# The first layer norm of a state-space, attention and codebook kernel: mean in closed form, deviation applied behind the first products

### What does this kernel compute?

```python
# x: (32, 64, 64, 2); h below: (32, 64, 1024), that is 64 tokens of 1024 features for each image
def tok(A_abslog, A_phase, C, L=1024):
    A = exp(A_abslog + 1j * A_phase); dtA = log(A)
    Cc = (C[..., 0] + 1j * C[..., 1]) * (A - 1.0) / dtA
    K = exp(dtA[:, :, None] * arange(L))              # powers of A, one for each feature
    return 2.0 * einsum('chn,hnl->chl', Cc, K).real
def layernorm(x): return (x - mean(x)) / sqrt(var(x) + 1e-5)
h = tok(...)
h = h + attention(layernorm(h), wq, wk, wv, wo)       # rotary, 32 heads, causal softmax
h = h + ffn(layernorm(h), qweight, lut4, bias)        # 4-bit codebook weights of 1024 x 1024
```

### What does the change do?

- The mean over a token's features is computed from a closed form of the geometric sum (`mean_inputs`, `means`): a trigonometric power A^1024 minus 1, times the input over A's logarithm, summed by one matmul. Its negative is added to the mix's accumulation in PSUM by one fp16 matmul per chunk (`centre`). So `x_high` and `x_low` are taken straight from the mix's banks; the means go back into the residual later, on GpSimd (`add_means`).
- The deviation is no longer applied to x. Squares are summed by VectorE (`sum_squares`) and TensorE, and the factor goes in as the scale of the q, k and v products (`turn_scale`, `value_scale`). A common power-free factor (`level`) is computed from the input's absolute sum and put in for range.
- In the mix each pair of matmuls with 64 columns becomes four with 32 columns, whose outputs go to PSUM partitions 0 to 63 and 64 to 127 by turns.
- `grow_input` goes in three steps, two of them between the mix's parts; the product of turns for the input powers and some of the norms are on GpSimd. The low half of the lookup table reads PSUM in place of SBUF.
- Weight pieces 4 to 7 have places of their own (`early`). Product 0 does its two high terms over all k first, then the low one. `match_first`, `match_plane(1)` and the last diagonals stand one product later.

```diff
-                for h in range(first, stop):
-                    o = MIX[c % 2][h // 8][0:HW, h % 8 * 64:(h % 8 + 1) * 64]
-                    nc.tensor.matmul(o, tab, w1[:, c, h].rearrange("p r i -> p (r i)"), start=True, stop=False)
-                    last = nc.tensor.matmul(o, tab, w2[c][:, h].rearrange("p r i -> p (r i)"), start=False, stop=True)
+                    for m, w in enumerate((w1[:, c, h], w2[c][:, h])):
+                        for b in range(2):
+                            nc.tensor.matmul(mix_bank(c)[b * HW:(b + 1) * HW, h * 32:(h + 1) * 32], tab,
+                                             w[:, b * J:(b + 1) * J].rearrange("p r i -> p (r i)"), start=(h == 0 and m == 0), stop=False)
+            def means():
+                pe.wait_ge(S["mean_in_ready"], 1)
+                nc.tensor.matmul(mean_bank, ones[:, :], mean_in.rearrange("p t i -> p (t i)"), start=True, stop=True).then_inc(S["mean_pe"], 1)
+            def centre(c):
+                pe.wait_ge(S["mean_ready"], 1)
+                nc.tensor.matmul(mix_bank(c)[:, :], pick[:, :], mean_rows[0:2 * 32, hs(c)].unsqueeze(2).broadcast_to([2 * 32, HC, J, IMAGES]),
+                                 start=False, stop=True).then_inc(S["mixed"], 1)
...
+            def token_variances():
+                pe.wait_ge(S["squares_ordered"], 1)
+                pe.wait_ge(S["x_lo"], 2)
...
+                if n == 0:
+                    for k in range(J):
+                        if k % 2 == 0:
+                            pe.wait_ge(S["w_hi"], 4 * u + k // 2 + 1)
+                        matmuls(k, HIGH_PAIRS, k == 0, False)
+                    for k in range(J):
+                        if k % 2 == 0:
+                            wait_low(pe, 4 * u + k // 2)
+                        matmuls(k, LOW_PAIRS, False, k == J - 1)
...
+            for part in range(len(MIX_PARTS)):
+                mix(part)
+                if part == 2:
+                    means()
+                if part == 4:
+                    centre(0)
+                    centre(1)
+                if part == 5:
+                    centre(2)
+            centre(3)
+            product(0)
+            for n in range(1, 8):
+                product(n, lambda k: token_variances() if (n, k) == VARIANCES_AT else None)
...
             def take_mix(c):
-                for half in range(2):
-                    for o in DIAGONALS_AT[2 * c + half]:
-                        diagonal(o)
-                    act.wait_ge(S["mixed"], 2 * c + half + 1)
...
+                act.wait_ge(S["mixed"], c + 1)
+                A_(x_chunk(0, c), in_chunk(c), ACT.Copy)
+                A_(resid_chunk(c), mix_bank(c)[:, :].rearrange("p (h x) -> p x h", x=J * IMAGES), ACT.Copy, scale=level[:, 0:1]).then_inc(S["mix_copied"], 1)
...
+            def x_low(c):
+                dve.wait_ge(S["mix_copied"], c + 1)
+                V.tensor_tensor(x_chunk(1, c), in_chunk(c), x_chunk(0, c), ALU.subtract).then_inc(S["x_lo"], 1)
+            def sum_squares(g):
+                dve.wait_ge(S["squared"], 2 * g + 2)
+                V.reduce_sum(square_sums[:, g], square[:, g].rearrange("p j i h -> p i h j"), AX.X).then_inc(S["square_summed"], 1)
+            def deviations():
+                dve.wait_ge(S["std_ready"], 1)
+                V.reciprocal(rstd_at[:, :], rstd_at[:, :]).then_inc(S["rstd_ready"], 1)
...
-            for g in range(2):
-                normalise(g, 0)
-                for part in range(1, PARTS):
-                    normalise(g, part)
...
+            mix_inputs(1)
+            grow_input(1)
+            mix_inputs(2)
+            lut_low()
+            grow_input(2)
+            mean_inputs()
+            mix_inputs(3)
+            mix_inputs(4)
+            mean_low()
+            for part in range(5, 8):
+                mix_inputs(part)
+            x_low(0)
+            x_low(1)
+            sum_squares(0)
+            x_low(2)
+            piece_lo(0)
+            piece_lo(1)
+            x_low(3)
+            sum_squares(1)
+            for m in EARLY:
+                piece_lo(m)
+            deviations()
...
+            def add_means(t):
+                Gp.tensor_tensor(resid[:, :, tile_cols(t)], resid[:, :, tile_cols(t)],
+                                 mean_all[:, tile_cols(t)].unsqueeze(1).broadcast_to([P, J, P]), ALU.add).then_inc(S["mean_added"], 1)
```

More of the change, by code:

```diff
@@ L223, in build @@
         w2_first = M1(F32, 2, HC, R, IMAGES)
+        early = wf_region[:, WF_WORDS // 2:WF_WORDS].rearrange("p (m w) -> p m w", m=len(EARLY))
         w1 = weights[:, 2].rearrange("p s j o -> p (s j o)").bitcast(F32).rearrange("p (c h r i) -> p c h r i", c=CHUNKS, h=HC, r=R)
@@ L244, in build @@
         cg2 = cg[:, 1]
[L245 to L250, removed]
+        t_2, f_mean = (A(F32, T) for _ in range(2))
+        mean_trig, mean_norm = (A(F32, 2, T) for _ in range(2))
+        mean_in = A(F32, T, IMAGES)
+        mean_rows = A(F16, T, IMAGES)
+        square_sums, square_images = A(F32, 2, IMAGES, PAIR), A(F32, IMAGES, 2, PAIR)
+        square = turns_at[:, 0:2 * J * P].rearrange("p (g j i h) -> p g j i h", g=2, j=J, i=IMAGES)
         B = carver(work, WORK)
@@ L334, in rotary @@
         def rotary(part, g):
-            return const[:, C_ROT.start + 2 * part + g:C_ROT.start + 2 * part + g + 1]
+            return turn_scale[:, g, part:part + 1]
         def qk_dst(n, s):
@@ L379, in pair_of, with mix_bank, in_chunk, x_chunk @@
             return v.rearrange("p j (i h) -> p j i h", h=T)[:, :, :, g * PAIR:(g + 1) * PAIR]
[L381 to L389, removed]
+        def mix_bank(c):
+            return (SC[0], SC[1], G[1], D[1])[c]
+        def in_chunk(c):
+            return mix_bank(c)[:, :].rearrange("p (h j i) -> p j i h", j=J, i=IMAGES)
+        def x_chunk(s, c):
+            return x_pair(s, c // 2)[:, :, :, c % 2 * HC:(c % 2 + 1) * HC]
+        def staged(m):
+            return early[:, (m - EARLY.start + 2) % len(EARLY)] if m in EARLY else stage[:, m % STAGES]
+        def wait_piece(engine, m):
+            if m in EARLY:
+                engine.wait_ge(S[f"w_early_{m - EARLY.start}"], 16)
+            else:
+                engine.wait_ge(S[f"w_loaded_{m % STAGES}"], 16 * (m // STAGES + (m < EARLY.start)))
+        def unit_free(u):
+            return 2 * u + 2
         def tile_cols(t):
@@ L436, in order_x @@
             s, low = at // 2, at % 2
+            for m in EARLY[0:2]:
+                wait_low(nc.gpsimd, m)
             for g in range(2):
@@ L449, in load_piece @@
             def load_piece(m):
[L450 to L453, removed]
+                if m in EARLY[2:]:
+                    sp.wait_ge(S["mixed"], 2)
+                elif m >= 2 * STAGES:
+                    wait_low(sp, m - STAGES if m - STAGES not in EARLY else m - 2 * STAGES)
+                landed = f"w_early_{m - EARLY.start}" if m in EARLY else f"w_loaded_{m % STAGES}"
+                sp.dma_start(staged(m), a["w_pieces"][m]).then_inc(S[landed], 16)
+            for m in range(STAGES + 2):
                 load_piece(m)
@@ L457, in _ @@
             sp.dma_start(top_words[:, :, :], a["top_words"]).then_inc(S["top_loaded"], 16)
-            for m in range(STAGES, PIECES):
+            for m in range(STAGES + 2, PIECES):
                 load_piece(m)
@@ L502, in _ @@
+            def token_variances():
+                pe.wait_ge(S["squares_ordered"], 1)
+                pe.wait_ge(S["x_lo"], 2)
+                for n in range(4):
+                    sums = (square_sums[:, n] if n < 2 else square_images[:, pair2(n - 2)]).rearrange("p a b h -> p (a b h)" if n >= 2 else "p a h -> p (a h)")
+                    last = nc.tensor.matmul(variances[:, n:n + 1], sums, ones[:, 0:1], start=(n == 0), stop=(n == 3))
+                last.then_inc(S["sum_pe"], 1)
             pe.wait_ge(S["ready_consts"], 1)
+            pe.wait_ge(S["input_summed"], 1)
@@ L503, in _ @@
+            nc.tensor.matmul(level_bank, ones[:, :], level_sum[:, :], start=True, stop=True).then_inc(S["level_pe"], 1)
+            pe.wait_ge(S["lifted"], 1)
             pe.wait_ge(S["grown"], 1)
@@ L508, in _ @@
             warm(WARM_UP[2], SC[1])
[L509 to L512, removed]
             def codebook_step(d):
@@ L538, in product, with matmuls @@
                 steps = list(steps_of(n))
+                def matmuls(k, pairs, first, stop):
+                    for m, (xp, wp) in enumerate(pairs):
+                        x = x_t[:, xp, k] if n < 8 else x_images(xp, k)
+                        last = nc.tensor.matmul(G[n % 2][:, :], x[:, tile * P:(tile + 1) * P], weights[:, u % SLOTS, wp, k],
+                                                start=(first and m == 0), stop=(stop and m == len(pairs) - 1))
+                    if stop:
+                        last.then_inc(S["prod_pe"], 1)
+                if n == 0:
+                    for k in range(J):
+                        if k % 2 == 0:
```

(30 more changed lines are left out.)

393 lines of the change are left out of this document (205 added, 188 removed).

### Where does the old version spend its time?

How to read it: one execution, slowest core, us unless ns; L and a number is a source line. 1 busy time by engine, 2 the same in 40 slices (tenths; PEclk the granted TensorE clock), 3 DMA queues, 4 the chain that set the end, 5 groups by cost and what they waited for, 6 DMA issues and landing times.

```text
span 202.4 us, 6150 instructions; the slowest of 8 cores (199.9 to 202.4 us)
## 1 busy us (share of the span) xinstructions
PE 172.4 (85%) x2580; PEld 130.1 (64%) x2580; DVE 154.4 (76%) x287; ACT 146.1 (72%) x296; POOL 123.4 (61%) x101
## 2 busy tenths in 40 slices
PE   0039599888998799699996999998799899899995
PEld 0039599763444446365562465448699899899995
DVE  3999999997949895966967797998938678566311
ACT  6999999749959599799884978976786445416400
POOL 0039999499888899998880466780565093372000
PEclk9999999999999999999999999999999999999999
DMA  6999400136197363643533366430000000000311
GB/s 81 289 304 337 158 5 3 40 126 206 46 299 201 124 208 106 209 121 119 183 107 104 104 185 190 150 107 3 3 3 3 5 0 5 3 3 0 107 55 52
DMA packets 7835, 22.02 MB, mean 109 GB/s; under 512 B 896, under 2 KB 3456, under 8 KB 7680
## 3 DMA queue, kind: packets, MB, share of 16 engines
q1 hardware_dynamic: 7808, 21.64, 35.1%
HBM read 20.59 MB, written 1.05 MB: 107 GB/s over the span
## 4 chain that ended last, share of the span: by engine, by line
DVE 32%; PE 23%; ACT 23%; issue 10%; DMA 6%; POOL 5%; DVEq 0%
PE bank L713 11%; ACT s_weights L751 5%; PE bank L637 5%; ACT s_stage L754 5%; DMA s_stage<-in_w_pieces 5%; DVE s_words L1119 4%; DVE s_wf_region L1134 4%; PE bank L526 3%; POOL s_work L1436 3%; DVE s_wf_region L1091 3%; ACT s_wf_region L838 2%; DVE bank L1084 2%; ACT s_coef L761 2%; POOL s_weights L1418 2%; DVE s_weights L1110 2%
## 5 line engine op out<-in xcount | busy, mean ns | idle before, releaser
L1418 POOL TENSOR_TENSOR s_weights<-s_stage,s_weights 128x1024 f16<-128x1024 f32 x25 | 58.3, 2336 | 19.4 <-ACT s_stage L754 19.3
L547 PE MATMUL bank<-s_weights,s_x_t 128*128 128x512 f16 x192 | 47.7, 379 | 1.6 <-DVE s_x_t L1168 1.5
L1134 DVE CAST_PREDICATED s_wf_region<-s_top_mask,bank 128x256 f16<-128x256 uint8 x64 | 24.7, 418 | 17.3 <-ACT s_wf_region L838 16.5
L751 ACT ACTIVATE s_weights<-s_stage 128x1024 f16<-128x1024 f32 x32 | 33.3, 1057 | 4.3 <-DMA s_stage<-in_w_pieces 4.3
L838 ACT ACTIVATE s_wf_region<-bank 128x256 f16<-128x256 f32 x64 | 22.7, 396 | 17.4 <-PE bank L526 17.1
L526 PEld LDWEIGHTS bank<-s_coef,s_words 128*128 128x128 fp8e4 x512 | 21.5, 98 | 16.0 <-DVE s_wf_region L1134 7.4
L526 PE MATMUL bank<-s_coef,s_words 128*128 128x64 f16 x512 | 24.9, 193 | 6.2 <-DVE s_wf_region L1134 4.8
L547 PEld LDWEIGHTS bank<-s_weights,s_x_t 128*128 128x128 f16 x192 | 16.6, 98 | 16.5 <-DVE s_x_t L1168 2.2
L754 ACT ACTIVATE s_stage<-s_stage 128x1024 f32<-128x1024 f32 x25 | 26.4, 1057 | 0.0
L637 PE MATMUL bank<-s_work,s_weights 128*128 128x128 f16 x384 | 26.0, 219 | 0.0
L713 PE MATMUL bank<-s_x_t,s_wf_region 128*128 128x128 f16 x384 | 22.6, 219 | 0.6 <-DVE s_resid L1302 0.6
(11 more groups left out here) (140 smaller groups left out, 338.6 us busy)
## 6 DMA issues: line engine op xcount, KB each, us to landing
s_stage<-in_w_pieces SPq DMA_DIRECT2D x32, 512.0 KB, 4.2
s_words<-in_plane_words SPq DMA_DIRECT2D x1, 3072.0 KB, 18.1
out_h<-s_resid SPq DMA_DIRECT2D x7, 128.0 KB, 1.9
s_work<-in_c_t SPq DMA_DIRECT2D x1, 256.0 KB, 5.2
s_top_words<-in_top_words SPq DMA_DIRECT2D x1, 132.5 KB, 17.7
out_h<-s_resid SPq DMA_DIRECT2D x2, 64.0 KB, 1.5
s_const<-in_c_float SPq DMA_DIRECT2D x1, 111.0 KB, 3.6
s_work<-in_front SPq DMA_DIRECT2D x1, 82.0 KB, 2.4
```

The lines of the kernel that those rows point to most:

```text
L547: last = nc.tensor.matmul(G[n % 2][:, :], x[:, tile * P:(tile + 1) * P], weights[:, u % SLOTS, wp, k], start=(k == 0 and m == 0), stop=(k ...
L751: hi = A_(weights[:, u % SLOTS, 0, 2 * q:2 * q + 2].rearrange("p k o -> p (k o)"), stage[:, m % STAGES], ACT.Copy, scale=WS)
L1134: V.copy_predicated(wf[:, :, j, blk * P:(blk + 1) * P], top_bytes[:, j % MASKS, blk * P:(blk + 1) * P].unsqueeze(1).broadcast_to([P, 2, P] ...
L1418: Gp.tensor_tensor(w[:, 1], stage[:, m % STAGES], w[:, 0], ALU.subtract).then_inc(S["w_lo_pool"], 1)
```

### How long did it take before?

| | us |
|---|---|
| median of 3 runs | 203.76 (203.43 to 204.66) |
| span of the profiled execution, slowest core | 202.4 |
| spans of the eight cores in it | 199.9 to 202.4 |
| TensorE, VectorE, ScalarE, GpSimd busy in it | 172.4, 154.4, 146.1, 123.4 |

### Faster or slower?

Slower: a run takes 3.0% more time than it did.

| | before | after |
|---|---|---|
| median, us | 204.21 (203.43 to 204.79, 4 runs) | 211.56 (210.3 to 213.13, 4 runs) |
| profiled execution, its own time and the longest span, us | span 202.4 | 210.3, span 208.5 |
| spans of the eight cores, us | 199.9 to 202.4 | 200.2 to 208.5 |

The ratio is 1.0303, with an interval of 1.026 to 1.0345: the kernel became slower by 3%. Two of the four runs after (212.78 and 213.13 us) were of the kind in which the cores of one die take over 1% longer than the other's, so the ratio is that of the other two, 210.30 and 210.34 us.

What follows compares the result with a forecast made beforehand. It took VectorE's part loop, then TensorE's mix, then the first norm to bound the kernel where the change acts. Product 2 starting 4.5 us sooner gave 203.8 - 4.5, about 199.3 us, between 194.5 and 206.5.

Steps and rivals of the forecast that it cites:

- the mix stays at 15 to 19 us: TensorE's mix, 256 matmuls of 32 columns: 15 to 19 us if time falls with columns or partition halves overlap.
- The centring and normalising passes go, and product 0 follows the mix directly: Behind the mix: the mean needs only products and one matmul during it, so product 0 starts about 5 us sooner.
- The lookup's low half becomes short: On VectorE ahead of the mix: the 2.30 us SBUF form of this table step becomes a short operation.
- The mix starts 2 us sooner: On TensorE: the mix was expected to begin 2 us earlier, with the lookup's low half on VectorE ahead of it shortened.
- A floor near 100 ns for each short matmul, as the strongest way to the other side: TensorE's mix: 256 matmuls take 26 us, product 2 starts 3 us later, kernel about 207 us; slower by over 1%: 0.21.
- the 39.5 forecast: End of the mix on TensorE, expected near 39.5 us, against near 38.7 us before the change.
- Product 2 starts 4.5 us sooner: Behind the first rotation, held up by VectorE's pieces, sums and factors: start near 51.5 us instead of 55.94.
- The later steps carry most of the gain to the end: After product 2: early places for pieces 4 to 7 and later codebook steps keep most of 4.5 us to the end.

### Why was the prediction wrong?

It forecast 199.3 us (194.5 to 206.5), with 0.21 for slower; 211.56 was measured, against 204.21 before, a ratio of 1.0303.

**The main cause: TensorE lost half of its clock for 20.5 to 23.9 us on most cores.** The granted clock falls from 1.00 to 0.50 (2.4 to 1.2 GHz) near 30 us, right behind a pause of TensorE, and comes back only when the changed mix is over and the first product's long matmuls run. The six cores that lost it in the profiled execution took 205.5 to 208.5 us, the two that kept it through the mix 200.2 and 200.3. With the pause filled by two dummy matmuls, and the warm-up made of fewer instructions, no core of 40 had a mean clock below 0.97, and the kernel took 204.95 us (ratio to the kernel before 1.0059 in place of 1.0303): about 2.4 of the 3.0% are the clock.

**The step that failed** is "the mix stays at 15 to 19 us": the prediction asked of the mix only whether short matmuls keep a floor, took every duration at the full clock, and had no term for the clock. On the core that ended last the mix ran from 21.5 to 49.5 us, 28 us, where a core that kept its clock took 19 and the kernel before 16, and product 0 started 5 us later than before rather than 5 sooner. Three pieces make the loss:
- *The pause.* The change gives TensorE more instructions (2,812 matmul records for 2,580) and puts a growth step and the mean's inputs on VectorE ahead of the mix's fourth part. On each core TensorE stops for 0.8 to 2.1 us with nothing to wait for, ending 2.2 to 2.4 us after a packet of instructions starts to arrive; then the fourth part is ready only at 29.5 us. With the stop removed by a shorter warm-up, VectorE's 1.35 us alone still brought the clock down on seven of eight cores (209.78 us). That the packet causes the stop is inferred from the times, and from the stop going with fewer instructions ahead of it, although a packet still came at 24.7 to 26.3 us.
- *The short columns.* The changed mix issues matmuls of 32 columns in pairs, both halves of the partitions starting within 7 to 13 ns and then nothing for some 100 ns at half clock. With 64 columns in each (every matmul computing both halves of the columns), the same pace and pauses of 1.2 to 1.7 us, the clock fell in the mix on none of eight cores, no core of 80 had a mean below 0.99, and the kernel took 203.78 us; the same kernel with 32 columns took 210.4 and lost the clock on seven of eight. With short matmuls one at a time on one half, in the old kernel, it stayed low for 58 us on six cores and the kernel took 243.01; about 15 us of that are the longer mix itself, as the two cores that kept the clock took 214.3 and 215.1. The profile's busy share doesn't show it: on the core that ended last TensorE was busy for 18.70 of 18.70 us from 35.3 to 54 us, with a granted clock of 0.50.
- *The combination.* The same short matmuls, put into the kernel before and alternating between the halves, cost nothing (203.75 against 203.65 us), and the clock there was back after 3.4 us. At half clock its matmuls start 40 and 66 ns apart by turns, where those of the changed kernel start in step. That this distance decides whether the clock comes back is a guess that no run tests: changing the accumulation flags (210.4 us) left the starts in step, and so did an attempt to set the halves off. Starts in step do not lower the clock by themselves, as with the pause filled all eight cores kept 1.00 with them. Why they are staggered in the one kernel and in step in the other is open; three cores of the changed kernel were staggered by 22 ns until 25 us and in step after.

The Trainium skill, "TensorE: Matmul & The Clock Gate", section "Part 1: The HAM clock gate", describes two clock levels set by recent activity of the engine; the levels 1.00 and 0.50 agree. In this kernel the level stayed at 0.50 through 18.70 us that the profile counts as fully busy, so the profile's busy share does not tell the level.

**Point by point, the rest:**
- *The centring and normalising passes go, and product 0 follows the mix directly*: right. Where the clock holds, product 0 starts at 40.35 us in place of 44.42, 4.1 us sooner where 5 were forecast.
- *The lookup's low half becomes short*: right, 0.30 us for 2.30. *The mix starts 2 us sooner*: 21.5 for 22.8, so 1.3.
- *A floor near 100 ns for each short matmul, as the strongest way to the other side*: the floor is there and larger, 117 ns, the same as for 64 columns, but one on each partition half run at once, a pair in 117 ns. At the full clock the mix's matmuls so take the 15 us that they took before; with the pauses and the centring matmuls it lasts 19 us for 16, and its end at 40.1 to 40.4 us is close to the 39.5 forecast. The forecast's way to "slower" was therefore not the one that came. The Trainium skill, "TensorE: Matmul & The Clock Gate", section "Part 3: Packing small matmuls", says that small matmuls on separate parts of the array run at once; the pair in 117 ns and 203.75 against 243.01 us agree.
- *Product 2 starts 4.5 us sooner*: mis-sized even at the full clock, 2 us (53.86 for 55.94). The variance matmuls and the wait ahead of them put 1.8 us between products 0 and 1, for 0.5 before, behind VectorE's second sum of squares (1.91 us, ending at 46.1).
- *The later steps carry most of the gain to the end*: wrong. With the clock kept, the lead in the mean over the eight cores was 3.7 us at product 0 and 1.8 at product 2; it grew again to 3.3 us near 120 us (no run tests what part the early places of the weight pieces have in that), and then fell to 2.4 at 134, 1.4 at 148 and 0 at the second norm's last statistics (175.14 for 175.08). Waits of ScalarE for weight pieces (3.8 us on one core, 0.7 before) stand in the first part of that fall, read from the trace only. The last piece was tested: adding the means back on GpSimd (2.35 us) stretches a VectorE mask from 1.22 to 3.19 us; with the means added late, the kernel took 202.75 us, 0.5% below the kernel before (ratio 0.9951 [0.9926, 0.9975]).

So the change was worth a fraction of what its first stage shows. Its gain at product 0 was some 4 us and at 120 us still 3.3; all of it was lost between there and the second norm; and the clock took about 5 us (2.4% of 204).

### What carries over to other kernels?

When a change cuts matmuls into shorter ones, or puts work in front of one of their inputs, price TensorE's clock as a term of its own: look for pauses before and inside a stretch of short matmuls, and ask whether that stretch is one that lets the clock return. Look at the granted clock of each core before any busy share, since a core with the clock at half can show 100% busy; and if some cores keep it, they are the experiment, already run. A gain early in a kernel with a shared engine later on is worth only what is left at the last wait: follow it by one landmark per stage.

### What did the runs show of the hardware?

- A matmul with fp32 operands and 64 weight columns takes 117 ns for 32 as for 64 moving columns on one partition half (213 ns at half clock); two on the two halves share that time.
- A stretch at half clock lasted 3.4 us in some forms of the mix and 20.5 to 58 us in others, with the same busy share. Paired matmuls of 32 columns, or single ones on one half, left the clock low until longer matmuls came; the same paired ones kept it at 1.00 where no pause stood before them.
- TensorE stopped for 0.8 to 2.1 us inside a stream with nothing to wait for in the profile, on all eight cores, 2.2 to 2.4 us behind a packet of 16 KB on an instruction queue.
- A VectorE mask over 128x2048 int32 took 3.19 us in place of 1.22 on core 5 while a GpSimd add of two SBUF operands ran (163.29 to 165.64): 165.64 + 1.22 is 166.86, and the mask ended at 166.73, as if it had waited for the add's end. The Trainium skill, "SBUF — State Buffer", section "SBUF: two separate sides", says that the two engines share a port pair which one instruction holds to its end; this agrees.
